# The stages behind two cross-attention loops moved inside the items of the loops

**Trace summary.** The page is one execution under the profiler, slowest core; times in us unless marked ns, Lnnn a source line. Parts: engine busy times, 40 slices in busy tenths (PEclk is TensorE's granted clock), DMA queues, the critical chain, the costliest instruction groups (busy, mean ns, idle before and its releaser), DMA issues. The chain is left out here.

```text
span 1826.9 us, 56971 instructions
## 1 busy us (share of the span) xinstructions
PE 1688.2 (92%) x20868; PEld 1354.7 (74%) x20868; DVE 1323.1 (72%) x3011; ACT 1125.2 (62%) x1483; POOL 624.8 (34%) x575
## 2 busy tenths in 40 slices
PE   4688869999999999999999889999999999999994
PEld 4544548778888888888887568888888888888873
DVE  3566558878888888888884657777777777777746
ACT  2256556666666666666666356666666666666651
POOL 1367545445555555555440301111111111111103
PEclk9889979999999999999999799999999999999988
DMA  3000046565555555566655066666666666666620
GB/s 93 1 0 0 1 103 141 123 132 138 138 138 138 138 138 139 137 138 140 137 124 131 17 144 135 139 138 138 139 135 137 139 137 138 138 138 140 133 54 21
DMA packets 92242, 206.97 MB, mean 113 GB/s; under 512 B 53533, under 2 KB 59453, under 8 KB 92157
## 3 DMA queue, kind: packets, MB, share of 16 engines
q1 hardware_dynamic: 90188, 204.85, 50.8%
q10 hardware_dynamic: 1968, 0.96, 0.2%
HBM read 51.83 MB, written 0.92 MB: 29 GB/s over the span
## 5 line engine op out<-in xcount | busy, mean ns | idle before, releaser
L1008 DVE TENSOR_REDUCE c_part_max<-ps 128x1 f32<-128x500 f32 x1344 | 829.2, 672 | 246.5 <-PE ps L1122 237.0
L1041 ACT ACTIVATE c_probs<-ps 125x896 f32<-125x896 f32 x768 | 701.8, 918 | 210.7 <-PE ps L1146 132.0
L1146 PEld LDWEIGHTS ps<-c_q_op,c_k_op 103*125 103x125 f32 x3072 | 429.6, 189 | 154.4 <-issue 65.2
L1122 PE MATMUL ps<-c_k_hi,c_q_blk 128*128 128x500 f32 x1344 | 506.7, 450 | 9.0 <-POOL c_q_blk L955 4.0
L1146 PE MATMUL ps<-c_q_op,c_k_op 103*125 103x224 f32 x3072 | 482.7, 286 | 27.5 <-ACT c_probs L1041 16.2
L965 POOL TENSOR_TENSOR c_q_op<-c_q_parts,quad_mask 96x224 fp32r<-96x224 f32 x256 | 135.1, 556 | 886.2 <-DMA c_q_parts<-oT_all 614.9
L1162 PE MATMUL ps<-c_probs,c_v_op 125*32 125x168 f32 (+1 forms) x12288 | 324.0, 262 | 0.0
L1162 PEld LDWEIGHTS ps<-c_probs,c_v_op 125*32 125x32 f32 x12288 | 284.3, 110 | 43.3 <-ACT c_probs L1041 14.9
L1122 PEld LDWEIGHTS ps<-c_k_hi,c_q_blk 128*128 128x128 f32 x1344 | 229.0, 193 | 84.0 <-DVE c_part_max L1008 55.8
L1103 PE MATMUL ps<-c_ctxT,wk 128*128 128x500 f32 x384 | 199.2, 603 | 3.5 <-ACT c_ctxT L1048 3.5
L1134 PE MATMUL ps<-wv,c_ctxT 128*125 128x128 f32 x1536 | 193.9, 276 | 0.7 <-ACT c_probs L1041 0.6
(11 more groups left out here) (139 smaller groups left out, 1346.8 us busy)
## 6 DMA issues: line engine op xcount, KB each, us to landing
c_k_op<-c_k_hi SPq DMA_DIRECT2D x512, 187.5 KB, 5.5
c_raw<-in_ctx_dram SPq DMA_DIRECT2D x64, 750.0 KB
c_k_op<-c_k_lo SPq DMA_DIRECT2D x256, 187.5 KB, 5.8
c_q_parts<-q_hi SPq DMA_DIRECT2D x512, 7.0 KB, 4.2
c_q_parts<-oT_all SPq DMA_DIRECT2D x256, 7.0 KB, 3.0
x_all<-in_x_dram SPq DMA_DIRECT2D x1, 896.0 KB, 4.7
out_dram<-p_yb SPq DMA_DIRECT2D x8, 112.0 KB, 1.9
w<-in_L_xattn_ff_w_dram ACTq DMA_DIRECT2D x1, 256.0 KB, 7.0
```

The lines of the kernel that those rows point to most:

```text
L1008: nc.vector.tensor_reduce(part_max[:, i // 3, i % 3:i % 3 + 1], ps[:, 4 + i % 3, 0:JB], AX.X, ALU.max).then_inc(m["max_done"], 1)
L1041: nc.scalar.activation(probs[(NT * u + n) % NB][:, :].rearrange("p (a n) -> p a n", a=2), ps[0:JP, 2 * k:2 * k + 2, 0:2 * GT], ACT.Exp).th ...
L1122: nc.tensor.matmul(ps[:, 4 + a, 0:JB], rows, k_hi[:, JB * a:JB * a + JB], start=True, stop=True).then_inc(m["max_scored"], 1)
L1146: mm = nc.tensor.matmul(ps[0:JP, 2 * k + g // 2, GT * (g % 2):GT * (g % 2) + GT], k_op[u][:, g, JP * n:JP * n + JP], q_op[u][:, g, :, :].r ...
```

**Starting point.**

| what | value |
|---|---|
| time, median of 3 | 1818.72 us (1818.62 to 1823.92) |
| the profiled execution: its own time, its span | 1829.41 us, 1826.9 us |
| TensorE busy, share of the span | 1688.2 us, 92% |
| VectorE busy | 1323.1 us, 72% |
| ScalarE busy | 1125.2 us, 62% |
| granted TensorE clock, mean | 0.97 of full speed |
| the 21 x 64 reductions of the maxima (VectorE) | 829.2 us |
| the 768 exponentials (ScalarE) | 701.8 us |

**Computes.**

```python
# layer 0
xq = _layernorm(result, ln2_g, ln2_b); xs = _layernorm(src, ln2_g, ln2_b)
k2, v2 = (_heads(t) for t in jnp.split(xs @ ed_wkv, 2, axis=-1)); q2 = _heads(xq @ ed_wq)
wei2 = jax.nn.softmax(jnp.einsum('bhtd,bhjd->bhtj', q2, k2) * scale, axis=-1)
result = result + _merge(jnp.einsum('bhtj,bhjd->bhtd', wei2, v2)) @ ed_wproj + ed_bproj
...
result = result + (h @ ff_w2 + ff_b2)
# layer 1, q = result of layer 0, k = v = context
attn = jax.nn.softmax(jnp.einsum('bqhd,bkhd->bhqk', q_, k_) / np.sqrt(qh), axis=-1)
out = jnp.einsum('bhqk,bkhd->bqhd', attn, v_).reshape(b, lq, V_DIM) @ Wo + bo
x = resid + out
return (x - mu) / jnp.sqrt(var + LN_EPS) * ln_g + ln_b
```

**Patch.** Both layers' items run in one block, and item 31 prepares item 32 as any other. The stage behind each layer is cut into groups ("units") of four batch rows (two pairs), each hosted by one later item: the rows of layer 0 in items 26 to 33, those of layer 1 in items 56 to 62; the last two pairs go singly, one in item 63 and one after it. Steps of a group stand between the scores of the host; where layer 1's queries are made, two of them stand in the item behind the host. A group's PSUM results take slots in the same two buffers, and ScalarE copies the sums out of PSUM before VectorE divides them (VectorE read PSUM itself before). The group's buffers exist once, where the stage before had two of each. The loops cover items 2 to 23 and 36 to 55; the others are unrolled.

The core of the diff, with TensorE's order; the other engines follow the same order:

```diff
-                with ExitStack() as own:
-                    cross_attention(nc, s, own, ps, ctx, 0, c0, t)
-                with ExitStack() as own:
-                    after_cross(nc, s, own, ps, 0, out)
-                with ExitStack() as own:
-                    cross_attention(nc, s, own, ps, ctx, 1, c0, t)
-            with ExitStack() as own:
-                after_cross(nc, s, own, ps, 1, out)
+                cross_attention(nc, s, loops, ps, ctx, c0, t, out)
 
...
+UNIT = [(0, UP * i, UP) for i in range(NU)] + [(1, UP * i, UP) for i in range(NU - 1)]
+UNIT += [(1, NP - 2, 1), (1, NP - 1, 1)]
+
+HOST = [26, 27, 28, 29, 30, 31, 32, 33, 56, 57, 58, 59, 60, 61, 62, 63, 64]
+UNIT_AT = {item: w for w, item in enumerate(HOST)}
+LOOPS = [range(2, 24), range(36, 56)]
+END = 2 * B
+
+
+def pairs_before(w):
+
+    return sum(UNIT[i][2] for i in range(w))
+
+
+def kind_of(b):
+
+    if not isinstance(b, int):
+        return "full"
+    return "last" if b == END - 1 else "no context" if b == END - 2 else "full"
+
+
+def slot_names(b):
+
+    w, late = UNIT_AT.get(b), UNIT_AT.get(b - 1)
+    here = w is not None
+    after = late is not None and UNIT[late][0] == 0
+    if b == END:
+        return ["sums0", "average", "projection"]
+    prepare, ahead = kind_of(b) != "last", kind_of(b) == "full"
+    order = [(0, True), (1, True), ("rows", after), (2, True), (3, True), ("sums0", here), (4, True), ("queries", after),
+             ("values0", prepare), ("sums1", here and UNIT[w][2] == 2), (5, True), (6, True), ("values1", prepare),
+             (7, True), (8, True), ("average", here), ("context0", ahead), (9, True), ("projection", here), (10, True),
+             (11, True), ("context1", ahead)]
+    return [name for name, used in order if used]
...
+    def unit_sums(pe, w, p, layer, index):
+        first_pair = UNIT[w][1]
+        slot_free(pe, index[0], False)
+        pe.wait_ge(m["sums_read"], B * layer + 2 * (first_pair + p + 1))
+        t0 = PT * (first_pair + p)
+        for j in range(GH):
+            mm = nc.tensor.transpose(ps[0:PT, 2 * index[1], 128 * j:128 * j + 128],
+                                     s["oT_all"][:, j, t0:t0 + PT], s["ident"][:, :])
+        mm.then_inc(m["u_turned"], 1)
+
+    def unit_average_turned(pe, w, index):
+        slot_free(pe, index[0], False)
+        pe.wait_ge(m["u_ao"], 2 * pairs_before(w + 1))
+        for p in range(UNIT[w][2]):
+            mm = nc.tensor.transpose(ps[:, 2 * index[1], PT * p:PT * p + PT],
+                                     ao[:, p, :, :, :].rearrange("p g k d -> p (g k d)"), s["ident"][0:PT, 0:PT])
+        mm.then_inc(m["u_ao_tr"], 1)
...
+    def read_unit_sums(act, w, p, index):
+        act.wait_ge(m["u_turned"], pairs_before(w) + p + 1)
+        if w > 0:
+            act.wait_ge(m["u_y"], w)
+        nc.scalar.activation(sums[:, p, :], ps[0:PT, 2 * index[1], :], ACT.Copy).then_inc(m["slot_read"], 1)
...
+    def unit_average(dve, w, p, index):
+        dve.wait_ge(m["slot_read"], index[0] + 1)
+        if w > 0:
+            dve.wait_ge(m["u_ao_tr"], w)
...
+    def unit_residual(dve, w, index):
+        layer, first_pair, n = UNIT[w]
+        dve.wait_ge(m["slot_read"], index[0] + 1)
+        if w > 0:
+            dve.wait_ge(m["u_y_tr"], min(w, NU))
+            dve.wait_ge(m["u_resid"], min(w, NU))
+        if w > NU:
+            dve.wait_ge(m["u_yhat"], pairs_before(w) - NP)
+        nc.vector.tensor_tensor(y[:, 0:n, :], y0[:, 0:n, :], s["resid"][:, first_pair:first_pair + n, :], ALU.add
+                                ).then_inc(m["u_y"], 1)
...
+        score(pe, b, u, 0, layer)
         if prepare:
-            project_keys(pe, b + 1, 2, 1 - u, False)
+            project_keys(pe, b + 1, 2, 1 - u, False, layer_of(b + 1, layer))
         maxima(1)
-        score(pe, b, u, 1, kind)
-        score(pe, b, u, 2, kind)
+        score(pe, b, u, 1, layer)
+        if after is not None:
+            unit_rows_turned(pe, after, at("rows"))
+        score(pe, b, u, 2, layer)
         if not first:
             for n in range(6, NT):
-                weighted_sum(pe, b - 1, 1 - u, n, "no context" if kind == "last" else "full")
-        score(pe, b, u, 3, kind)
+                weighted_sum(pe, b - 1, 1 - u, n, layer_of(b - 1, layer))
+        score(pe, b, u, 3, layer)
+        if here is not None:
+            unit_sums(pe, here, 0, UNIT[here][0], at("sums0"))
         maxima(2)
-        score(pe, b, u, 4, kind)
+        score(pe, b, u, 4, layer)
+        if after is not None:
+            unit_queries(pe, after, at("queries"), at("rows"))
         maxima(2)
         if prepare:
-            project_values(pe, b + 1, 0, (slot(b, VALUES_SLOT[0]), VALUES_SLOT[0] % 2), False)
+            project_values(pe, b + 1, 0, at("values0"), False, layer_of(b + 1, layer))
         maxima(2)
-        score(pe, b, u, 5, kind)
+        if here is not None and UNIT[here][2] == 2:
+            unit_sums(pe, here, 1, UNIT[here][0], at("sums1"))
+        score(pe, b, u, 5, layer)
         maxima(2)
-        score(pe, b, u, 6, kind)
+        score(pe, b, u, 6, layer)
         maxima(1)
         if prepare:
-            project_values(pe, b + 1, 1, (slot(b, VALUES_SLOT[1]), VALUES_SLOT[1] % 2), False)
+            project_values(pe, b + 1, 1, at("values1"), False, layer_of(b + 1, layer))
         maxima(2)
-        score(pe, b, u, 7, kind)
-        score(pe, b, u, 8, kind)
+        score(pe, b, u, 7, layer)
+        score(pe, b, u, 8, layer)
         maxima(3)
         for n in range(0, 6):
-            weighted_sum(pe, b, u, n, kind)
+            weighted_sum(pe, b, u, n, layer)
+        if here is not None:
+            unit_average_turned(pe, here, at("average"))
         maxima(2)
         if ahead:
-            transpose_ctx(pe, b + 2, u, 0, (slot(b, CTX_SLOT[0]), CTX_SLOT[0] % 2), False)
+            transpose_ctx(pe, b + 2, u, 0, at("context0"), False, layer_of(b + 2, layer))
         maxima(2)
-        score(pe, b, u, 9, kind)
+        score(pe, b, u, 9, layer)
         maxima(2)
-        score(pe, b, u, 10, kind)
-        if ahead and kind != "bridge":
-            project_keys(pe, b + 2, 0, u, False)
-        score(pe, b, u, 11, kind)
-        if prepare and kind != "bridge":
+        if here is not None:
+            unit_projection(pe, here, UNIT[here][0], at("projection"), at("average"))
+        score(pe, b, u, 10, layer)
+        if ahead:
+            project_keys(pe, b + 2, 0, u, False, layer_of(b + 2, layer))
+        score(pe, b, u, 11, layer)
+        if prepare:
             turn_maxima(pe, b + 1)
         if ahead:
-            transpose_ctx(pe, b + 2, u, 1, (slot(b, CTX_SLOT[1]), CTX_SLOT[1] % 2), False)
-        if ahead and kind != "bridge":
-            project_keys(pe, b + 2, 1, u, False)
-        assert not prepare or kind == "bridge" or next(done, None) is None
-
-    def scalar_step(act, b, u, first, kind):
-        prepare, ahead = kind != "last", kind not in ("no context", "last")
-        exponential(act, b, u, 0, kind, first)
+            transpose_ctx(pe, b + 2, u, 1, at("context1"), False, layer_of(b + 2, layer))
+            project_keys(pe, b + 2, 1, u, False, layer_of(b + 2, layer))
+        assert not prepare or next(done, None) is None
...
+            w = UNIT_AT[END]
+            unit_sums(pe, w, 0, 1, slot(END, "sums0", 1))
+            unit_average_turned(pe, w, slot(END, "average", 1))
+            unit_projection(pe, w, 1, slot(END, "projection", 1), slot(END, "average", 1))
```

More of the change, by code:

```diff
@@ new lines, with slot, layer_of @@
+PROLOGUE_SLOTS = 6
+PLAIN = slot_names(LOOPS[0].start)
+FIRST_SLOT = [PROLOGUE_SLOTS]
+for _b in range(END):
+    FIRST_SLOT.append(FIRST_SLOT[-1] + len(slot_names(_b)))
+def slot(b, name, layer):
+    if isinstance(b, int):
+        index = FIRST_SLOT[b] + slot_names(b).index(name)
+        return index, index % 2
+    start = LOOPS[layer].start
+    k = PLAIN.index(name)
+    return len(PLAIN) * (b - start) + FIRST_SLOT[start] + k, k % 2
+def layer_of(q, layer):
+    return q // B if isinstance(q, int) else layer
@@ L881, in cross_attention @@
     NM = 3 * SM
+    sums = sb("sums", [PT, UP, 512])
+    y0 = sums[:, 0, 0:UP * C].rearrange("p (a n) -> p a n", n=C)
+    rden = sb("rden", [PT, UP, G, GH])
+    ao = sb("ao", [PT, UP, G, GH, D])
+    turned = sb("turned", [C, UT])
+    y = sb("y", [PT, UP, C])
+    q32 = sb("q32", [C, UT])
+    y_stats, y_mv = sb("y_stats", [PT, UP, 6]), sb("y_mv", [PT, UP, 2])
+    y_ve, y_rstd = sb("y_ve", [PT, UP]), sb("y_rstd", [PT, UP])
+    yhat, yg, yb = (xhat[0][0:PT, UP * i:UP * i + UP, :] for i in range(3))
+    out_pairs = out.rearrange("b t d -> (b t) d").rearrange("(n p) d -> p n d", p=PT)
     def loaded(q, u):
@@ L889, in queries_copied, with key_bias, columns, load @@
         return m[f"q_copied{u}"], CPY // 2 * (q - u) + CPY
[L891 to L930, removed]
+    def key_bias(layer):
+        return s["cols"][:, BK:BK + 1] if layer == 1 else s["kv_bias"][:, 0:1]
```

(187 more changed lines are left out.)

599 lines of the change are left out of this document (232 added, 367 removed).

**Forecast.** TensorE was taken to set the pace wherever items run undisturbed. Removing 81 us and adding 28 us of its work and 16 us of stalls gave -37 us, hence 1782 us, between 1768 and 1798.

**Effect.** Run time went down by 1.0%.

| | before | after |
|---|---|---|
| time, median of 4 runs | 1818.68 us (1818.62 to 1823.92) | 1801.01 us (1797.84 to 1804.08) |
| profiled execution: its own time, its span | 1829.41 us, 1826.9 us | 1797.84 us, 1796.1 us |
| ratio, 95% interval | | 0.9897 [0.9881, 0.9913] |

The kernel became 17.7 us faster; 37 us had been forecast. The profiled execution of before is 10.7 us above the median of its kernel: three of its early items took 25.8, 23.2 and 26.8 us where others take 22.84, and the mean granted clock was 0.94 from 310 to 340 and from 380 to 410 us, not 1.00. The two spans are therefore compared from item to item and not as wholes.

The account below looks back on a forecast made before the run.

Parts of the forecast that it names:

- the break between the layers: Mid-kernel, last items without preparation, stage for all rows, pipeline refill: about 55 us, all on the path, would go.
- the stage at the end: After the last sums are copied: 39.7 us before, about 14 us for one remaining pair, so about 26 us go.
- TensorE's own work: Groups' transposes and projections inside full items: 2 us each in the first layer, 1.6 in the second, some 28 us added.
- The saving: Time removed between the layers and at the kernel's end: together about 81 us.
- The stall term: In host items, ScalarE's reads of shared buffers fall between neighbouring scores: 0.5 to 1.5 us per group, 16 us in all.
- VectorE's 2 to 3 us: VectorE's added work for the groups in host items: 2 to 3 us, mostly fitting its gaps.
- The way to the other side: All 16 hosts stall TensorE about 5 us through delayed maxima, returning 81 us: about 1826 us; chance of slower 0.03.

**Why the direction was right and the size wrong.**

The forecast was that the kernel loses about 81 us (55 of the break between the layers, 26 of the stage at the end) and gets 44 us back in longer items (28 of TensorE's own work, 16 of stalls), so about 37 us faster. It became 17.7 us faster (1818.68 to 1801.01 us, ratio 0.9897 [0.9881, 0.9913]).

**Main cause of the outcome.** The break and most of the last stage went, about 80 us, and the groups put into the items cost about 64 us in their hosts. With the groups alone left out, the kernel took 1743.0 us (ratio 0.9565 [0.9532, 0.9598], 79 us off) and its items kept 22.84 us but for a few single ones, also where the layers meet. With them, a host of layer 0 took 28.2 to 29.2 us and one of layer 1 25.8 us.

**The saving: right.** The break was priced at 55 us by the period of the items, the end at 26 us. In the trace before, the three intervals that held the break are 53.4 us longer than plain items. The time from the last copy of sums to the end fell from 39.7 to 10.4 us, by 29.3 us: the single last pair needs less than the 14 us estimated. Nothing of it was given back where the blocks were joined. The parts read from the traces add up: 53.4 + 29.3 - 64.5 = 18.2 us saved, against 17.7 us measured.

**The stall term: wrong, and the reason for the miss.** The forecast allowed 0.5 to 1.5 us of stall for each group, 16 us in all, and held that VectorE's 2 to 3 us mostly fit its gaps. The hosts cost 64.5 us and not 44, and two waits alone cost 21.3 us of it (43.2 us are left without them):

- *The order of the two buffers.* Rows turned between scores 1 and 2 take the other buffer, so score 2 falls into the buffer of score 1 and must wait for its exponential, 0.81 us of TensorE in each such item. With only this step moved behind the 2.5 us of weighted sums, each of these items lost 1.1 us, or 2.1 us where the move also freed TensorE of a wait behind VectorE and GpSimd, 11.9 us together. The length of ScalarE's added reads does not count: cut to one column, with VectorE's work out, they changed no host (27.31 us with either).
- *VectorE did not fit its gaps.* Without its work in the groups, 9.5 us went in layer 0 and 3.0 us in layer 1. In a host of layer 0 score 1 starts 0.34 us late, because VectorE adds the residual before it makes the low part of the keys, and TensorE's first product for the maxima waits for that part, and the weighted sums start another 0.47 us late, because VectorE divides the group's second pair before it takes the maxima. In three hosts (items 27 to 29) 1.0 us more went. VectorE's sums now lie in SBUF, where it read PSUM before, so that its product of sums and reciprocals has two SBUF inputs, and behind GpSimd's context normalisation one such product stood 2.75 us in place of 0.18 us. TensorE then waited 0.61 us for the maximum behind it. The Trainium skill, page SBUF — State Buffer, section Who interferes with whom, states that a VectorE instruction with two SBUF inputs contends with a GpSimd instruction that reads SBUF, through a shared read interface, and calls this an exclusive lock. The trace agrees with it: the 2.75 us end 0.06 us behind GpSimd's 2.85 us. The addition of the residual took 1.14 us in thirteen and 0.62 us in one of the fourteen items in which GpSimd was at work, and 0.42 us for the last group of four rows, where GpSimd was idle; that this is the same contention was not tried.

With both taken away (the division, residual and norm of the groups left out), the hosts keep 43.2 us and the ratio is 0.9788 [0.9748, 0.9829], 39 us off: about what was forecast. That the two waits have the size of the 20 us missed does not make them the whole miss: if 28 us stand for TensorE's own work, as forecast, the stalls came to 64.5 - 28 = 36.5 us in place of 16, the two waits are 21.3 us of these, and 15 us are not divided further.

**TensorE's own work: not a term to add.** The forecast put 28 us of it on a full engine. With every product of the groups issued twice, 27 us of TensorE's time by the trace, the hosts grew by 9.8 us only: in a host of 28.2 us, the 2.1 us of the second copy added 0.47 us and took 0.71 us from TensorE's idle time, and the rest lies in time that the records had already counted as busy. Busy time in these records is thus not the time of a full engine. The term and the stalls are not independent, and that the sum of 44 us comes near the 43.2 us left is partly luck: it is not confirmed part by part.

**The way to the other side** (each host stalls TensorE by about 5 us, 1826 us) came half true: a host of layer 0 took 5.3 to 6.3 us over a plain item, TensorE's own work included, but one of layer 1 only 2.9 us.

**Open.** How the remaining 43 us divide between TensorE's instructions and shorter waits of the same kind (score 5 of a host stands 0.28 us behind ScalarE's read of the values) was not tried apart. Not tried either were a division that reads PSUM as before, which would test the contention with GpSimd directly, and an order in which every group step keeps the buffers in step with the scores.

**What to carry to other kernels.**

Before work is put into the loop of a full engine, write down for each added step which buffer it takes and which wait the next regular step inherits: an odd step in a ring of two makes its neighbour wait for the step just ahead of it (0.81 us here), and placed behind a long stretch of other work the same step costs 1.1 us less. Check also where the operands of the moved work lie: an operation that read PSUM and now reads two SBUF tiles can meet another engine's work (2.75 us in place of 0.18 here). Price moved work by a host item measured whole, since own work and waits share the same time, and do not take an engine's busy share for the part of it that is used up.

**What was not expected of the hardware.**

VectorE's product of 112x32 elements, 0.18 us alone, took 2.75 us when it started 0.16 us after a GpSimd instruction of 2.85 us, while its two reciprocals, with one SBUF input, took 0.22 and 0.12 us beside the GpSimd instruction before that, as they do where GpSimd is idle. In the kernel with the rows moved, it started in the gap of 0.09 us between the two GpSimd instructions (at 950.44 us; GpSimd's next started at 950.49 us) and took 0.18 us: a small shift in time decides between the two.
